# Residuals of a Macaron Mamba block: added by TensorE and copied out by ScalarE instead of added by VectorE, with two neighbours moved

## The chip, the cores and the metric

The kernel runs on one core of one Trainium2 chip. A core has TensorE (matmuls, results into PSUM), VectorE (DVE in the profile), ScalarE (ACT), GpSimd (POOL) and SyncE (SP, here only a queue of DMAs). Each engine takes its own instructions in the order in which the program writes them and waits for the others at semaphores. The metric is the device time of one execution in microseconds; lower is better. Everything is float32 except two masks in bfloat16.

## The reference

Sixteen sequences of 256 tokens and 128 features go through three residual steps.

```python
x = x + 0.5 * ffn(layernorm(x))      # first half step
x = x + ssm(layernorm(x))            # selective state space model
x = x + 0.5 * ffn(layernorm(x))      # second half step

# ffn: every linear layer quantizes input and weight to FP4 in blocks of 16
h = silu(fp4_linear(x, w_gate)) * fp4_linear(x, w_up);  return fp4_linear(h, w_down)

# ssm: 256 channels, 16 states
xi, z = split(x @ in_proj_w.T);  xc = silu(conv4(xi) + conv_b)
dt_raw, B, C = split(xc @ x_proj_w.T);  dt = softplus(dt_raw @ dt_proj_w.T + dt_proj_b)
dA = exp(dt * A);  dBx = dt * xc * B
h_t = dA_t * h_(t-1) + dBx_t;  y = sum over states of h * C   # the scan
return ((y + xc * D) * silu(z)) @ out_proj_w.T
```

## The kernel before

All engines run the same loop over iterations `i`. In iteration `i` the 16 states of sequence `i` are scanned, in eight chunks `c` of two states `j`. Around the scans lie the other stages of other sequences: the front of the state space model of sequence `i+1` (norm, convolution, `dt`), its back end for sequence `i-1` (`k.tail`), and one feed-forward pass (`k.head`, `k.body`, `k.end`, one iteration apart) that holds two token tiles of a sequence's first half step and two tiles of another one's second half step. So a full iteration has all of them, the first and last ones only some. Up to iteration -1 no state is scanned, and after iteration 15 only feed-forward work is left. The order on every engine is written out by hand.

What touches the change:

- `scan_state(k, c, j)` (L711) is VectorE's scan of one state. It reads `dA`, which ScalarE fills with two exponentials (`dA(k, c, j)`, L463). Most of these go into two PSUM buffers `dA_ps` that are used in turn, so that filling one waits for the scan before the last one. Five states use buffers in SBUF.
- `hC` (L368) is GpSimd's product of a finished chunk with `C`. TensorE sums it over states (`sum_states`, L878).
- `dBx` (L691) is VectorE's product for the next chunk.
- At the end of chunk 6 VectorE makes three residuals: `fx` (L782), output of the state space model in `g_ps` plus `x1`, `yo` (L790), half of the second feed-forward result in `f_ps` plus `fx`, which is the kernel's output, and `x1` (L793), the same for the first half step. The last two sit behind one semaphore, `down_ps`, and are announced by `f_res`.
- `x1` is normalised next: statistics on VectorE (`p_bn`, `p_mv`, L667 and L672), scale and shift on GpSimd (L349 to L355), the product on ScalarE (`p_n`, L483).
- `dt` is summed from three terms in `a_ps` by TensorE (L1005), copied by ScalarE (L569), and multiplied with `xc` by VectorE (`dtx_ps`, L805). The next sequence's `dBx` need it.
- `h_q` (L613 and L617) are the two VectorE steps that round the hidden layer. L613 reads `h_m`, which ScalarE makes from `h_xn` (L430), and `h_xn` itself.
- TensorE turns `x_xn` (L1020) so that ScalarE can copy it to `xqT` (L572), which stands ahead of L430 on ScalarE.

Of the kernel before, what the change touches and what calls it, by code (L numbers as in the profile page):

```python
# [11 lines left out]
def macaron_mamba_kernel(nc, x, in_proj_w, conv_w, conv_b, x_proj_w, dt_proj_w, dt_proj_b, A_log, D, out_proj_w,  # L12
# [47 lines left out]
    with ctx:  # L60
        def sb(name, shape, dt=FP32):
            return ctx.enter_context(nc.sbuf_tensor(name, shape, dt))
# [29 lines left out]
        minus_ident = sb("minus_ident", [P, P])  # L92
        minus_half = sb("minus_half", [P, NT])
# [326 lines left out]
        def _(act):  # L420
# [79 lines left out]
            def iteration(k):  # L500
# [63 lines left out]

                dA(k, 6, 0)
                dA(k, 6, 1)
                if k.prep:
                    act.wait_ge(S["dt_sum"], pr)
                    nc.scalar.copy(dt[1 - par][:], a_ps[:]).then_inc(S["dt_ok"], 1)  # L569
# [3 lines left out]
                dA(k, 7, 0)  # L573
# [18 lines left out]
        def _(dve):  # L592
# [26 lines left out]
            def weights():  # L619
# [35 lines left out]
                nc.vector.tensor_scalar(minus_ident[:], ident[:], -1.0, None, ALU.mult).then_inc(S["dtw_ok"], 1)  # L655
                dve.wait_ge(S["wt_sb"], NH)
# [58 lines left out]
            def iteration(k):  # L715
# [63 lines left out]
                if k.tail:  # L779

                    dve.wait_ge(S["o_ps"], tails(i))
                    nc.vector.tensor_tensor(fx[n][:, TS:NT, :], g_ps[:, 0:TS * DM].rearrange("p (t d) -> p t d", d=DM),  # L782
                                            x1[(n - 1) % RING][:], ALU.add).then_inc(S["x2_ok"], 1)
                if k.end:

                    ea, eb = k.end
                    dve.wait_ge(S["down_ps"], feeds(i - 3))
                    if eb == NT:
                        wait_past(dve, "y_out", 16 * (i - 5))
                        last = nc.vector.scalar_tensor_tensor(yo[n % 2][:], f_ps[:, TS:NT, :], 0.5,  # L790
                                                              fx[(n - 3) % RING][:, TS:NT, :], ALU.mult, ALU.add)
                    if ea == 0:
                        last = nc.vector.scalar_tensor_tensor(x1[(n + 2) % RING][:], f_ps[:, 0:TS, :], 0.5,  # L793
                                                              fx[(n - 3) % RING][:, 0:TS, :], ALU.mult, ALU.add)
                    last.then_inc(S["f_res"], 1)
# [28 lines left out]
        def _(pe):  # L824
# [25 lines left out]
            def others():  # L850
# [10 lines left out]
                pe.wait_ge(S["dtw_ok"], NH + 2)  # L861
# [40 lines left out]
            def iteration(k):  # L902
# [72 lines left out]
                if k.tail:  # L975
                    pe.wait_ge(S["y3_evac"], tails(i))
                    for t in range(TS):
                        for hh in range(NH):
                            last = nc.tensor.matmul(g_ps[:, t * DM:(t + 1) * DM], y3T[:, hh, t * P:(t + 1) * P],  # L979
# [84 lines left out]
```

## Time and profile before

| | |
|---|---|
| three runs | 808.81, 806.52, 808.57 us, median 808.57 us |
| the profiled execution | 807.56 us, of which the span from first to last instruction is 805.8 us |
| VectorE busy | 719.3 us, 89% |
| TensorE, matmuls busy | 581.8 us, 72% |
| GpSimd busy | 564.2 us, 70% |
| ScalarE busy | 524.9 us, 65% |
| TensorE's mean granted clock | 0.852 of full |

The span has three parts. Up to about 81 us weights are prepared and the pipeline fills. From there to about 754 us VectorE scans. The rest is the last feed-forward work. Busy times are means over these parts, so that they don't tell which engine is waited for in each of them; the rows below do.

### The profile page before, as it was taken

The numbers are of one execution on the slowest core, as the hardware profiler recorded it, in microseconds if no ns is written. First come the engines' busy times: TensorE is split into PE (matmuls) and PEld (weight loads), VectorE is DVE, ScalarE is ACT, GpSimd is POOL, SyncE is SP. The second block draws the span as 40 slices with busy tenths as digits, with TensorE's granted clock in tenths as the row PEclk, the third lists the DMA queues.
The fourth block names the chain that finished last, engine by engine and source line by source line (L and its number), as shares of the span: only waits on it lengthen the run. The fifth ranks groups of instructions, "written<-read, shape, count | busy, mean of one in ns | idle before, by whom it ended". The sixth has DMA issues, their size and how long they took to land. (4 is left out here: it accounts for less than half of the span.)

```text
span 805.8 us, 9317 instructions
## 1 busy us (share of the span) xinstructions
PE 581.8 (72%) x2903; PEld 444.9 (55%) x2903; DVE 719.3 (89%) x1031; ACT 524.9 (65%) x1159; POOL 564.2 (70%) x382
## 2 busy tenths in 40 slices
PE   2577777778676768586787777785878868766565
PEld 1254556656564657465665556574756646556443
DVE  7334989999999999999999999999999999989733
ACT  3545767677767666767767676768676667664443
POOL 4331869686868687877778687778787787767532
PEclk9968878889898979899898989798989989787766
DMA  3005142333231513233322315132233224330000
GB/s 82 1 7 184 56 144 99 118 100 119 87 131 55 170 53 123 101 107 118 105 68 89 135 54 168 54 118 100 107 112 107 76 79 146 112 118 15 7 7 20
DMA packets 30060, 73.54 MB, mean 91 GB/s; under 512 B 3291, under 2 KB 13628, under 8 KB 30012
## 3 DMA queue, kind: packets, MB, share of 16 engines
q1 hardware_dynamic: 29024, 72.53, 26.9%
q10 hardware_dynamic: 988, 0.43, 0.2%
q8 instruction: 23, 0.38, 0.2%
q14 instruction: 25, 0.20, 0.1%
HBM read 70.33 MB, written 2.62 MB: 91 GB/s over the span
## 5 line engine op out<-in xcount | busy, mean ns | idle before, releaser
L368 POOL TENSOR_TENSOR hC<-hs,BC 128x1024 f32<-128x1024 f32 x128 | 359.6, 2809 | 30.0 <-DVE hs L711 29.3
L711 DVE TENSOR_TENSOR_SCAN hs<-dA_ps,dBx 128x512 f32<-128x512 f32 x176 | 211.4, 1209 | 6.0 <-ACT dA_ps L463 5.7
L463 ACT ACTIVATE dA_ps<-dt,negA 128x255 f32<-128x255 f32 x352 | 151.8, 467 | 53.5 <-DVE hs L711 53.2
L878 PE MATMUL y_ps<-ident,hC 128*128 128x128 f32 x1024 | 146.2, 290 | 16.3 <-POOL hC L368 16.1
L691 DVE TENSOR_TENSOR dBx<-BC,dtx_ps 128x1024 f32<-128x1024 f32 x128 | 152.8, 1194 | 0.0
L878 PEld LDWEIGHTS y_ps<-ident,hC 128*128 128x128 f32 x1024 | 127.4, 151 | 30.2 <-POOL hC L368 20.7
L711 DVE TENSOR_TENSOR_SCAN hs<-dA_sb,dBx 128x512 f32<-128x512 f32 x80 | 110.0, 1407 | 0.0
L892 PE MATMUL f_ps<-wguT,xqT 128*128 128x352 f32 x64 | 35.8, 651 | 62.5 <-ACT xc L521 62.5
L360 POOL TENSOR_TENSOR x_xn<-x_q,x_sc 128x256 f32<-128x256 f32 (+1 forms) x22 | 18.2, 829 | 80.6 <-DVE x_q L617 80.6
L899 PE MATMUL f_ps<-ident,h_xn 128*128 128x128 f32 (+1 forms) x128 | 24.6, 303 | 63.8 <-ACT hqT L498 50.9
L920 PE MATMUL a_ps<-nT,inT 128*128 128x256 f32 x256 | 70.4, 437 | 0.0
L463 ACT ACTIVATE dA_sb<-dt,negA 128x255 f32<-128x255 f32 x160 | 68.4, 496 | 0.0
L349 POOL TENSOR_TENSOR f_rstd<-f_mv,eps 128x2 f32<-128x2 f32 (+1 forms) x22 | 22.2, 1009 | 64.3 <-DVE f_mv L672 64.3
L920 PEld LDWEIGHTS a_ps<-nT,inT 128*128 128x128 f32 x256 | 59.3, 232 | 11.9
L993 PE MATMUL f_ps<-wdT,hqT 128*128 128x128 f32 (+1 forms) x384 | 61.0, 326 | 2.7 <-ACT hqT L498 2.7
L993 PEld LDWEIGHTS f_ps<-wdT,hqT 128*128 128x128 f32 (+1 forms) x384 | 57.2, 236 | 5.5 <-ACT hqT L498 5.1
L892 PEld LDWEIGHTS f_ps<-wguT,xqT 128*128 128x128 f32 x64 | 15.4, 271 | 72.2 <-ACT zs L517 64.8
L899 PEld LDWEIGHTS f_ps<-ident,h_xn 128*128 128x128 f32 (+1 forms) x128 | 14.8, 142 | 72.5 <-ACT hqT L498 55.7
L360 POOL TENSOR_TENSOR h_xn<-h_q,h_sc 128x704 f32<-128x704 f32 (+1 forms) x22 | 42.6, 1935 | 7.9 <-DVE h_q L617 7.9
L569 ACT COPY dt<-a_ps 128x512 f32<-128x512 f32 x16 | 9.4, 587 | 56.5 <-PE a_ps L1005 56.5
L360 POOL TENSOR_TENSOR h_xn<-h,h_inv 128x704 f32<-128x704 f32 (+1 forms) x22 | 42.6, 1934 | 2.8 <-DVE h_inv L607 2.6
L914 PE MATMUL f_ps<-inT,nT 128*128 128x256 f32 x64 | 31.0, 636 | 16.8 <-ACT nT L584 16.7
(144 smaller groups left out, 1194.3 us busy)
## 6 DMA issues: line engine op xcount, KB each, us to landing
BC<-bc_rows SPq DMA_DIRECT2D x64, 1024.0 KB, 6.0
fx<-in_L_attn_x_dram SPq DMA_DIRECT2D x16, 128.0 KB, 2.1
out_dram<-yo SPq DMA_DIRECT2D x16, 128.0 KB, 1.9
bc_rows<-bc SPq DMA_DIRECT2D x16, 32.0 KB, 1.5
in_raw<-in_L_attn_in_proj_w_dram ACTq DMA_DIRECT2D x1, 256.0 KB
sg<-in_L_ffn_w_down_dram SPq DMA_DIRECT2D x1, 176.0 KB, 4.0
sg<-in_L_ffn_w_gate_dram SPq DMA_DIRECT2D x1, 128.0 KB, 3.6
sg<-in_L_ffn_w_up_dram SPq DMA_DIRECT2D x1, 128.0 KB, 3.9
```

The source lines that it names most:

```text
L349: nc.gpsimd.tensor_tensor(rs[:, a:b], mv[:, a:b, 1], eps[:, a:b], ALU.add).then_inc(S[name + "_var"], 1)
L360: nc.gpsimd.tensor_tensor(blocks(dst), blocks(src), per_block(scale, nb), ALU.mult).then_inc(S[done], 1)
L368: nc.gpsimd.tensor_tensor(hC[b][:], hs[b][:], C.unsqueeze(2).to_broadcast([P, CN, NH, L]), ALU.mult).then_inc(S["hC_ok"], 1)
L463: last = nc.scalar.activation(dst[:, hh, 1:L], dt[p][:, hh, 1:L], ACT.Exp, scale=negA[:, hh, s:s + 1])
L691: nc.vector.tensor_tensor(dBx[c % 2][:], BC[g][:, 0, at:at + CN, :].unsqueeze(2).to_broadcast([P, CN, NH, L]), dtx_ps[:].unsqueeze(1).to_b ...
L711: nc.vector.tensor_tensor_scan(hs[s][:, j].rearrange(flat), dA.rearrange(flat), dBx[c % 2][:, j].rearrange(flat), 0.0, ALU.mult, ALU.add). ...
L878: last = nc.tensor.matmul(y_ps[:, t, hh * P:(hh + 1) * P], hC[c % RING][:, j, hh, t * P:(t + 1) * P], ident[:], is_transpose=True, start=F ...
L892: nc.tensor.matmul(g[:, 0:FI], lhsT, wguT[:, 0, :], start=True, stop=True)
L899: last = nc.tensor.transpose(hidden_banks[q][0:rows, t * P:(t + 1) * P], h_xn[:, t, r:r + rows], ident[:])
L914: last = nc.tensor.matmul(f_ps[:].rearrange(flat)[:, t * DI:(t + 1) * DI], nT[:, TAPS - 1 + t * P:TAPS - 1 + (t + 1) * P], inT[:, NH * TAP ...
L920: last = nc.tensor.matmul(a_ps[:, hh, :], inT[:, hh * TAPS + q, :], nT[:, q:q + L], start=(q == 0), stop=(q == TAPS - 1))
L993: last = nc.tensor.matmul(f_ps[:, t, :], hqT[0:rows, q, t * P:(t + 1) * P], wdT[0:rows, q, :], start=(q == 0), stop=(q == NF - 1))
```

## The change

VectorE's three additions are gone. TensorE adds each residual as one more matmul of the accumulation: the identity times `x1` in `g_ps`, and a new constant `two_ident`, twice the identity, times `fx` in `f_ps`, since that sum is halved on its way out. ScalarE then copies `g_ps` to `fx`, and `f_ps` with a scale of 0.5 to `x1` and `yo`. On ScalarE the copy of `fx` stands ahead of `dA(k, 6, 0)`, the other two behind `dA(k, 6, 1)`, and `dA(k, 7, 0)` moves from behind the copies of `dt` and `xqT` to ahead of them. On TensorE `sum_states(k, 3)` moves from ahead of the `dt` sum to behind it.

```diff
@@ ScalarE
+                if k.tail:
+                    act.wait_ge(S["o_ps"], tails(i))
+                    nc.scalar.copy(fx[n][:, TS:NT, :], g_ps[:, 0:TS * DM].rearrange("p (t d) -> p t d", d=DM)
+                                   ).then_inc(S["x2_ok"], 1)
                 dA(k, 6, 0)
                 dA(k, 6, 1)
+                if k.end:
+
+                    ea, eb = k.end
+                    act.wait_ge(S["down_ps"], feeds(i - 3))
+                    if ea == 0:
+                        last = nc.scalar.activation(x1[(n + 2) % RING][:], f_ps[:, 0:TS, :], ACT.Copy, scale=0.5)
+                    if eb == NT:
+                        wait_past(act, "y_out", 16 * (i - 5))
+                        last = nc.scalar.activation(yo[n % 2][:], f_ps[:, TS:NT, :], ACT.Copy, scale=0.5)
+                    last.then_inc(S["f_res"], 1)
+                dA(k, 7, 0)
                 if k.prep:
                     act.wait_ge(S["dt_sum"], pr)
                     nc.scalar.copy(dt[1 - par][:], a_ps[:]).then_inc(S["dt_ok"], 1)
                 if k.head:
                     act.wait_ge(S["x_trans"], feeds(i - 1))
                     nc.scalar.copy(xqT[:, ha * P:hb * P], u_ps[:, ha * P:hb * P]).then_inc(S["x_evac"], 1)
-                dA(k, 7, 0)
@@ VectorE
-                if k.tail:
-
-                    dve.wait_ge(S["o_ps"], tails(i))
-                    nc.vector.tensor_tensor(fx[n][:, TS:NT, :], g_ps[:, 0:TS * DM].rearrange("p (t d) -> p t d", d=DM),
-                                            x1[(n - 1) % RING][:], ALU.add).then_inc(S["x2_ok"], 1)
-                if k.end:
...
-                    last.then_inc(S["f_res"], 1)
                 scan_state(k, 6, 1)
@@ TensorE
-                            last = nc.tensor.matmul(g_ps[:, t * DM:(t + 1) * DM], y3T[:, hh, t * P:(t + 1) * P],
-                                                    opT[:, hh, :], start=(hh == 0), stop=(hh == NH - 1))
+                            nc.tensor.matmul(g_ps[:, t * DM:(t + 1) * DM], y3T[:, hh, t * P:(t + 1) * P],
+                                             opT[:, hh, :], start=(hh == 0), stop=False)
+                        last = nc.tensor.matmul(g_ps[:, t * DM:(t + 1) * DM], ident[:], x1[(k.n - 1) % RING][:, t, :],
+                                                start=False, stop=True)
...
+                        last = nc.tensor.matmul(f_ps[:, t, :], two_ident[:], fx[(k.n - 3) % RING][:, t, :],
+                                                start=False, stop=True)
                     last.then_inc(S["down_ps"], 1)
 
 
-                sum_states(k, 3)
                 if k.prep:
...
+
+                sum_states(k, 3)
```

On ScalarE, in a full iteration, from the third copy of the hidden layer on, the program had this order (`hqT` is the transposed hidden layer; `dA_ps0` and `dA_ps1` are the two PSUM buffers):

```order
L498 COPY hqT<-f_ps 96x512
L463 ACTIVATE dA_ps0<-dt1,negA 128x255 x2
L463 ACTIVATE dA_ps1<-dt1,negA 128x255 x2
L569 COPY dt0<-a_ps 128x512
L572 COPY xqT<-u_ps 128x512
L463 ACTIVATE dA_ps0<-dt1,negA 128x255 x2
L430 ACTIVATE h_m<-h_xn 128x1408
```

With the change the same stretch of ScalarE's order reads:

```order
L499 COPY hqT<-f_ps 96x512
L568 COPY fx1<-g_ps 128x256
L464 ACTIVATE dA_ps0<-dt1,negA 128x255 x2
L464 ACTIVATE dA_ps1<-dt1,negA 128x255 x2
L577 ACTIVATE x1_3<-f_ps 128x256
L580 ACTIVATE yo_1<-f_ps 128x256
L464 ACTIVATE dA_ps0<-dt1,negA 128x255 x2
L585 COPY dt0<-a_ps 128x512
L588 COPY xqT<-u_ps 128x512
L431 ACTIVATE h_m<-h_xn 128x1408
```

Three copies came in, and the third pair of exponentials now stands ahead of the copy of `dt`.

On TensorE, in the same full iteration, from the sum of chunk 2 to the turning of `x_xn`, the order was:

```order
L878 MATMUL y_ps<-ident,hC2 128x128 x8
L993 MATMUL f_ps<-wdT,hqT 128x128 x12
L878 MATMUL y_ps<-ident,hC3 128x128 x8
L1005 MATMUL a_ps<-sp_lost,minus_ident 128x512
L1005 MATMUL a_ps<-sp_ln,ident 128x512
L1005 MATMUL a_ps<-sp_relu,ident 128x512
L878 MATMUL y_ps<-ident,hC0 128x128 x8
L1020 MATMUL u_ps<-ident,x_xn 128x128 x4
```

With the change it is:

```order
L877 MATMUL y_ps<-ident,hC2 128x128 x8
L994 MATMUL f_ps<-wdT,hqT 128x128 x3
L996 MATMUL f_ps<-fx2,two_ident 128x128
L994 MATMUL f_ps<-wdT,hqT 128x128 x3
L996 MATMUL f_ps<-fx2,two_ident 128x128
L994 MATMUL f_ps<-wdT,hqT 128x128 x3
L996 MATMUL f_ps<-fx2,two_ident 128x128
L994 MATMUL f_ps<-wdT,hqT 128x128 x3
L996 MATMUL f_ps<-fx2,two_ident 128x128
L1007 MATMUL a_ps<-sp_lost,minus_ident 128x512
L1007 MATMUL a_ps<-sp_ln,ident 128x512
L1007 MATMUL a_ps<-sp_relu,ident 128x512
```

Four matmuls came in ahead of the `dt` sum and one sum over states went behind it. Every matmul of L993 and L1005 leaves two records in the trace.

## Rows read from the trace of the kernel before

**Rows 1.** VectorE in time order, full iteration: start us, us, what [idle before].

```profile
452.02 0.42 DVE L782 TENSOR_TENSOR fx<-g_ps,x 128x256 f32<-128x256 f32 x1
...
452.68 0.41 DVE L793 SCALAR_TENSOR_TENSOR x<-f_ps,fx 128x256 f32<-128x256 f32 x1
453.01 1.21 DVE L711 TENSOR_TENSOR_SCAN hs<-dA_ps,dBx 128x512 f32<-128x512 f32 x1
...
454.74 0.15 DVE L672 BATCH_NORM_AGGREGATE p_mv<-p_bn 128x2 f32<-128x6 f32 x1
454.81 0.68 DVE L805 TENSOR_TENSOR dtx_ps<-a_ps,xc 128x512 f32<-128x512 f32 x1
455.61 1.22 DVE L711 TENSOR_TENSOR_SCAN hs<-dA_ps,dBx 128x512 f32<-128x512 f32 x1
...
457.86 2.38 DVE L613 SCALAR_TENSOR_TENSOR h_q<-h_m,h_xn 128x1408 f32<-128x1408 bf16 x1
```

**Rows 2.** GpSimd in time order, same iteration.

```profile
451.48 2.59 POOL L360 TENSOR_TENSOR h_xn<-h,h_inv 128x1408 f32<-128x1408 f32 x1
454.97 0.20 POOL L349 TENSOR_TENSOR p_rstd<-p_mv,eps 128x2 f32<-128x2 f32 x1 [0.91 <-DVE p_mv L672]
...
456.40 2.36 POOL L368 TENSOR_TENSOR hC<-hs,BC 128x1024 f32<-128x1024 f32 x1
```

**Rows 3.** ScalarE in time order, same iteration.

```profile
449.11 0.87 ACT L463 ACTIVATE dA_ps<-dt,negA 128x255 f32<-128x255 f32 x2 [1.92 <-DVE hs L711]
452.91 0.59 ACT L569 COPY dt<-a_ps 128x512 f32<-128x512 f32 x1 [2.92 <-PE a_ps L1005]
454.22 0.59 ACT L572 COPY xqT<-u_ps 128x512 f32<-128x512 f32 x1 [0.72 <-PE u_ps L1020]
...
455.51 1.36 ACT L430 ACTIVATE h_m<-h_xn 128x1408 bf16<-128x1408 f32 x1
...
464.12 0.87 ACT L463 ACTIVATE dA_ps<-dt,negA 128x255 f32<-128x255 f32 x2 [2.23 <-DVE hs L711]
```

**Rows 4.** TensorE in time order, same iteration and into the next.

```profile
446.51 2.91 PE L993 MATMUL f_ps<-wdT,hqT 128*128 128x128 f32 x24
...
449.25 1.04 PE L878 MATMUL y_ps<-ident,hC 128*128 128x128 f32 x8
450.13 1.02 PE L1005 MATMUL a_ps<-sp_lost,minus_ident 128*128 128x512 f32 x2
...
489.70 0.64 PE L899 MATMUL f_ps<-ident,h_xn 128*96 128x128 f32 x4 [2.71 <-ACT hqT L498]
```

**Rows 5.** Groups by line, shapes apart: ScalarE's copy of 128x256 out of PSUM.

```profile
L584 ACT COPY nT<-a_ps 128x256 f32<-128x256 f32 x16 | 5.6, 352 | 0.5 <-PE a_ps L1035 0.5
```

**Rows 6.** VectorE in time order, two iterations with less feed-forward work.

```profile
114.59 1.22 DVE L711 TENSOR_TENSOR_SCAN hs<-dA_ps,dBx 128x512 f32<-128x512 f32 x1 [0.88 <-ACT dA_ps L463]
...
711.85 0.70 DVE L805 TENSOR_TENSOR dtx_ps<-a_ps,xc 128x512 f32<-128x512 f32 x1 [2.11 <-ACT dt L569]
```

**Rows 7.** VectorE's waits: who waited for whom, us in total, times, longest.

```profile
DVE yo L790 <- PE f_ps L993: 15.4, 4, 6.8
...
DVE x L793 <- PE f_ps L993: 6.2, 2, 3.3
```

**Rows 8.** TensorE and ScalarE in time order, last feed-forward passes.

```profile
763.97 1.64 PE L979 MATMUL g_ps<-opT,y3T 128*128 128x128 f32 x8 [1.22 <-ACT y3T L537]
...
766.50 2.93 PE L993 MATMUL f_ps<-wdT,hqT 128*128 128x128 f32 x12 [0.46 <-ACT hqT L498]
...
793.32 0.79 ACT L430 ACTIVATE h_m<-h_xn 128x704 bf16<-128x704 f32 x1 [1.90 <-POOL h_xn L360]
```

**Rows 9.** TensorE in time order, the down projection of a later full iteration.

```profile
621.28 4.42 PE L993 MATMUL f_ps<-wdT,hqT 128*128 128x128 f32 x24
```

**Rows 10.** Stretches: us, busy us of PE, PEld, DVE, ACT, POOL (instructions), clock, DMA.

```profile
270.00:630.00 360.00, 274.66 (x1479) 213.25 (x1479) 356.74 (x462) 248.99 (x545) 281.73 (x163) 0.89 0.30 100
750.00:806.00 56.00, 33.74 (x124) 24.41 (x124) 24.27 (x52) 22.27 (x42) 18.93 (x21) 0.63 0.04 10
```

More of the change, by code:

```diff
@@ L92, in macaron_mamba_kernel @@
         minus_ident = sb("minus_ident", [P, P])
+        two_ident = sb("two_ident", [P, P])
         minus_half = sb("minus_half", [P, NT])
@@ L655, in weights @@
                 nc.vector.tensor_scalar(minus_ident[:], ident[:], -1.0, None, ALU.mult).then_inc(S["dtw_ok"], 1)
+                nc.vector.tensor_scalar(two_ident[:], ident[:], 2.0, None, ALU.mult).then_inc(S["dtw_ok"], 1)
                 dve.wait_ge(S["wt_sb"], NH)
@@ L778, in iteration @@
                 dBx_chunk(k, 7)
-                if k.tail:
-                    dve.wait_ge(S["o_ps"], tails(i))
-                    nc.vector.tensor_tensor(fx[n][:, TS:NT, :], g_ps[:, 0:TS * DM].rearrange("p (t d) -> p t d", d=DM),
-                                            x1[(n - 1) % RING][:], ALU.add).then_inc(S["x2_ok"], 1)
-                if k.end:
[L786 to L794, printed above, removed]
-                    last.then_inc(S["f_res"], 1)
                 scan_state(k, 6, 1)
@@ L860, in others @@
                 pe.wait_ge(S["wt_sb"], TURNED)
-                pe.wait_ge(S["dtw_ok"], NH + 2)
+                pe.wait_ge(S["dtw_ok"], NH + 3)
             def sum_states(k, c):
@@ L992, in iteration @@
                         for q, (_, rows) in enumerate(FCH):
-                            last = nc.tensor.matmul(f_ps[:, t, :], hqT[0:rows, q, t * P:(t + 1) * P], wdT[0:rows, q, :],
-                                                    start=(q == 0), stop=(q == NF - 1))
+                            nc.tensor.matmul(f_ps[:, t, :], hqT[0:rows, q, t * P:(t + 1) * P], wdT[0:rows, q, :],
+                                             start=(q == 0), stop=False)
+                        last = nc.tensor.matmul(f_ps[:, t, :], two_ident[:], fx[(k.n - 3) % RING][:, t, :],
+                                                start=False, stop=True)
                     last.then_inc(S["down_ps"], 1)
-                sum_states(k, 3)
                 if k.prep:
```

## The prediction

> **What bounds the kernel now.** I read the stretches first: which engine has no idle time, and where. From 270 to 630 us VectorE is busy for 356.7 of 360 us, TensorE for 275 and ScalarE for 249 [rows 10]. So in the middle each VectorE instruction taken away is time, as long as nothing else that VectorE needs comes too late. In the last 56 us VectorE is busy for 24 us only, and TensorE's granted clock is 0.63 there, so mostly at the lower of its two levels [rows 10]. There the chain runs from engine to engine, and VectorE's residuals wait for the down projection L993: `yo` in four iterations, `x1` in two, the first ones of the program [rows 7]. So the change takes work from the engine that bounds the middle and puts work into the chain that bounds the ends.
>
> Next I read one full iteration on all engines, and ask at each instruction what held it. VectorE spends 452.02 to 453.01 on the three residuals, 0.99 us, then scans, makes the statistics `p_mv` (ready at 454.89), multiplies `dt` (454.81) and scans at 455.61 [rows 1]. The row to stop at is L613, 2.38 us from 457.86 to 460.24 [rows 1]. GpSimd's product `hC` runs from 456.40 to 458.76 [rows 2], and L613 ends 1.48 us after that. In the other full iterations the distance is also 1.5 us, though L613 takes anything from 2.0 to 2.6. I read this as L613 really needing 1.5 us and standing still until GpSimd is through. So its end is set by GpSimd, and GpSimd's `hC` is set by `p_mv`, for which it waited 0.91 us [rows 2]. The Trainium skill (SBUF — State Buffer, Who interferes with whom) says the same: VectorE with two SBUF inputs and GpSimd share a pair of ports, and whoever issues first keeps it for its whole instruction.
>
> **Removed from VectorE, full iteration.** The three residuals are 0.99 us. With them gone the scan starts at 452.02, `p_mv` is ready at 453.90 and the multiplication of `dt` can start at 453.82.
>
> **Is `dt` there by then?** L993's 24 records are 12 matmuls in 2.91 us, 0.24 each [rows 4]. Four more are 0.97. The sum over states that leaves the place ahead of the `dt` sum took 449.25 to 450.13, 0.88 [rows 4]. So the `dt` sum starts 0.09 later, and the copy of `dt`, which was at 452.91 for 0.59 [rows 3], ends at 453.6. VectorE comes at 453.82: no wait, with 0.2 to spare.
>
> **The copies on ScalarE.** A copy of this size out of PSUM takes 0.35 [rows 5]. With the scale of 0.5 the trace has none. Its bounds are nothing above the plain copy, and the 0.41 that VectorE's own residual took [rows 1]; I take 0.35, the nearest row. L993 ends at 446.51 + 2.91 + 0.97 = 450.4, `x1` and `yo` are out at 451.1, and the statistics want `x1` at 453.15: 2 us of cover. The moved pair of exponentials (0.87, as the pair at 449.11) follows until 452.0, ahead of the copy of `dt`, where ScalarE idled 2.92 us before [rows 3]. So these cost nothing. The copy of `fx` stands ahead of the pair for chunk 6, which is filled long before its scan. The two extra matmuls of L979 end in the 2.71 us in which TensorE waited for ScalarE at 489.70 [rows 4]. Without that cover they would cost 0.5 us.
>
> **What is late next.** `dA` of the first state of chunk 7 is now ready at 452.0, so the scan at 455.61 can start right after the multiplication of `dt`, at about 454.45: 1.15 us earlier, 0.99 for the residuals and the rest for the wait for ScalarE. L613 would then be ready at 456.7. But the sum over states is now ahead of the turning of `x_xn`, so `xqT` is copied 0.97 later, at 455.2, and `h_m`, which has lost the 0.87 pair ahead of it, starts at 455.6 and ends at 457.0 [rows 3]. And GpSimd's `hC` starts not 0.99 but 0.9 earlier, since GpSimd waited for only 0.91 [rows 2]: it ends at 457.86. So L613 ends at 459.35. The full iteration gains 0.9 us, and both the earlier scan and the later `h_m` vanish in GpSimd's time. ScalarE waited 2.23 us for VectorE at 464.12 [rows 3]. It now has 2.23 - 0.9 - 0.1 = 1.2 left, so its loop does not bind.
>
> There are nine such iterations (residuals at 274 to 628 us): 9 x 0.9 = 8.1 us.
>
> **The seven other iterations that scan.** In three (109, 669, 708 us) VectorE waits 0.88 for `dA` of chunk 7 behind the copy of `dt` [rows 6], and for `dt` too, up to 2.11 [rows 6]. Residuals gone there only lengthen that wait for `dt`; what counts is that the 0.88 goes and that the `dt` sum moves by 0.88 less the added matmuls (0.5 to 1.0). I take 0.9 to 1.4, 3.4 for the three. In four (148, 188, 230, 747 us) two residuals go, 0.33 each, 2.7 in all with a little for the wait at `dA`. Sum 6.1. The middle gives 14.2 us.
>
> **The ends.** At 766.50 L993 is 6 matmuls in 2.93 us, 0.49 each: twice the middle's, so the lower level [rows 8]. Two more in each of six passes [rows 7] are 6 x 0.98 = 5.9. L979 takes 1.64 for four matmuls [rows 8], two more are 0.8, in the one last pass that has them. On ScalarE `h_m` at 793.32 [rows 8] ran while L993 did; now it stands behind the copy of `yo`, which waits for L993: I take 0.6 for what is no longer hidden. The new constant is 0.1 once. Sum 7.4. Lower bound: all these at the higher level, 6 x 0.48 + 0.4 + 0.4 = 3.7. Upper bound, with the whole 0.79 of `h_m` twice and the copies in the chain of six passes at 0.35: 10.
>
> **Sum.** 807.56 - 14.2 + 7.4 = 800.8 us for an execution like the profiled one. The median of the runs is 1.0 above that execution, its lowest run 1.0 below. I say 801.
>
> **Rivals.**
> - *VectorE's whole gain is kept or more* (0.08). If VectorE reached L613 before GpSimd began `hC`, L613 would take 1.5 and gain 0.9 on top of 1.15, 2.0 in each of nine: 807.56 - 18 - 6.1 + 7.4 = 790.9. If GpSimd simply doesn't hold it, 1.15 each: 798.6. Against it: L613 is ready at 457.0 and `hC` begins at 455.5. By the Trainium skill's rule named above, issue order alone decides, so the distance of 1.5 us between those two is what would have to turn round.
> - *The middle gives half* (0.14). The freed time goes into waits for `dt` or for ScalarE, which has more copies and 1.2 us of slack by my count. Then 807.56 - 7.1 + 7.4 = 807.9, no change. For it: the `dt` sum is spare by 0.2 only. Against: a `dt` late by up to 1 us still hides behind `hC`.
> - *Slower: TensorE falls to the lower level in the down projection* (0.10). Place: L993 of full iterations, now 16 matmuls instead of 12. At 0.49 they take 7.8 instead of 3.9, `dt` is 3.9 late, 1.1 of it is covered (0.2, and 0.9 until `hC` ends), so each such iteration loses 2.8 against the sum above. The kernel is slower than before from three on; five give 800.8 + 14 = 814.8. For it: at 621.28 the 24 records took 4.42 instead of 2.91 [rows 9]. Against: that is one of the nine, and more matmuls give TensorE less idle time. The Trainium skill (TensorE: Matmul & The Clock Gate) ties the granted clock to the array's activity; by that the ends would cost nearer 3.7 than 7.4, and the time would be 797.
>
> **How the numbers follow.** My forecast has 0.68, with 797 to 804.5 for itself from the bounds of the ends. The rivals have 0.08, 0.14 and 0.10. What a measurement of this kernel can tell from no change is about 0.3%, 2.4 us. Faster by more: 0.66 of the forecast, 0.08, and 0.04 of the half case: 0.78. Within: 0.02 and 0.10, 0.12. Slower: 0.10. The range that leaves out 2 in 10 is 796 to 807.5: it takes in the half case nearly whole, and leaves out most of the first rival and the slow one.
>
> **What the profile after would show.** No VectorE instruction between the `dBx` of chunk 7 and the scan; full iterations 0.9 us shorter; the scan of chunk 7's first state with no wait for `dA`; L613 still ending 1.5 us after GpSimd's `hC`, and no shorter than now; no wait at the multiplication of `dt` in full iterations; ScalarE's wait at the first `dA` after it down from 2.2 to about 1.2; L993 at 16 and 8 matmuls with 0.24 and 0.49 each; the last 56 us some 5 us longer. I am wrong if `dt` comes over 1 us later than VectorE, if ScalarE never waits for VectorE's scans any more, or if the ends cost more than the middle gives.

## The result, and the profile after

| | before | after |
|---|---|---|
| median | 808.41 us | 793.74 us |
| lowest to highest of four runs | 806.52 to 808.81 | 792.98 to 794.50 |
| the profiled execution | 807.56, span 805.8 | 794.50, span 792.7 |
| TensorE's mean granted clock in it | 0.852 | 0.879 |

After over before is 0.9823 (95% interval 0.9804 to 0.9842): 14.7 us faster, where 7.6 were forecast. The direction was right, and the time fell 2.3 us below the range.

To find the place, I cut both traces at the sixteen starts of L744 (L760 after), VectorE's product `y`, one in each iteration that scans. The 13.1 us between the two spans lie as follows.

| stretch | before | after | gain | forecast |
|---|---|---|---|---|
| start of the program, read at the first `dtx` (77.27 and 78.91 us) | | | -1.64 | in the -7.4 |
| nine full iterations | 397.15 | 389.82 | 7.33 | 8.1 |
| three short ones (109, 669, 708 us) | | | 1.54, 0.83, 3.73 | 3.4 in all |
| four others (148, 188, 230, 747 us) | | | 2.68 | 2.7 |
| last stretch, after the sixteenth `y` | 46.9 | 48.30 | -1.4 | in the -7.4 |

So two terms are off: one short iteration gained 3.73 where 0.9 to 1.4 stood, and the ends cost 3.0 where 7.4 stood.

**A full iteration.** VectorE, GpSimd, ScalarE and TensorE of the iteration that answers to [rows 1 to 4], by start, duration in us, engine, line, operation and in brackets the wait ahead of it:

```profile
446.80 1.22 DVE L727 TENSOR_TENSOR_SCAN hs<-dA_ps,dBx 128x512 f32<-128x512 f32 x1
...
448.59 0.67 DVE L804 TENSOR_TENSOR dtx_ps<-a_ps,xc 128x512 f32<-128x512 f32 x1
449.18 1.21 DVE L727 TENSOR_TENSOR_SCAN hs<-dA_ps,dBx 128x512 f32<-128x512 f32 x1
450.30 1.20 DVE L707 TENSOR_TENSOR dBx<-BC,dtx_ps 128x1024 f32<-128x1024 f32 x1
451.67 2.40 DVE L628 SCALAR_TENSOR_TENSOR h_q<-h_m,h_xn 128x1408 f32<-128x1408 bf16 x1 [0.18 <-ACT h_m L431]
```
```profile
446.25 2.58 POOL L361 TENSOR_TENSOR h_xn<-h,h_inv 128x1408 f32<-128x1408 f32 x1
448.79 0.19 POOL L350 TENSOR_TENSOR p_rstd<-p_mv,eps 128x2 f32<-128x2 f32 x1
...
450.22 2.36 POOL L369 TENSOR_TENSOR hC<-hs,BC 128x1024 f32<-128x1024 f32 x1
```
```profile
447.60 0.59 ACT L585 COPY dt<-a_ps 128x512 f32<-128x512 f32 x1 [0.92 <-PE a_ps L1007]
449.78 0.59 ACT L588 COPY xqT<-u_ps 128x512 f32<-128x512 f32 x1 [1.60 <-PE u_ps L1024]
450.26 1.38 ACT L431 ACTIVATE h_m<-h_xn 128x1408 bf16<-128x1408 f32 x1
...
457.94 0.87 ACT L464 ACTIVATE dA_ps<-dt,negA 128x255 f32<-128x255 f32 x2 [1.29 <-DVE hs L727]
```
```profile
441.18 0.90 PE L994 MATMUL f_ps<-wdT,hqT 128*128 128x128 f32 x6
441.91 0.39 PE L996 MATMUL f_ps<-fx,two_ident 128*128 128x128 f32 x2
...
444.82 1.02 PE L1007 MATMUL a_ps<-sp_lost,minus_ident 128*128 128x512 f32 x2
```

The scan at 449.18 follows the multiplication of `dt` with no wait. The step named L613 before is L628 now. It ends at 454.07, 1.49 after `hC` ended at 452.58: the distance of [rows 1, 2]. GpSimd's wait of 0.91 for `p_mv` is gone, its queue is full, and ScalarE's wait at 457.94 is 1.29, from 2.23 [rows 3]. An added matmul (two records) takes 0.22 to 0.23 from its start to the next one's, where 0.24 was forecast.

**In four of the nine `dt` is late.** Such an iteration:

```profile
361.80 0.70 DVE L804 TENSOR_TENSOR dtx_ps<-a_ps,xc 128x512 f32<-128x512 f32 x1 [0.73 <-ACT dt L585]
...
365.19 1.62 DVE L628 SCALAR_TENSOR_TENSOR h_q<-h_m,h_xn 128x1408 f32<-128x1408 bf16 x1 [0.46 <-ACT h_m L431]
```
```profile
353.41 1.49 PE L994 MATMUL f_ps<-wdT,hqT 128*128 128x128 f32 x6
...
356.54 0.83 PE L994 MATMUL f_ps<-wdT,hqT 128*128 128x128 f32 x6
```

The first half of this down projection ran at TensorE's lower level (1.49 for six records, at 353.41) and the second at the higher (0.83, at 356.54). `dtx` waits, and L628, which then comes after `hC`, takes 1.62. The iteration at 580 us is like it. In the two others (317 and 536 us) the whole projection was at the higher level, and `dt` still came 0.47 and 0.59 late. The one ahead of 317 us began so:

```profile
310.85 0.90 PE L994 MATMUL f_ps<-wdT,hqT 128*128 128x128 f32 x6
```

The level alone doesn't decide it: in three further full iterations part of the projection was at the lower level too, and `dt` was there in time. What differs is also when the projection began. Counted from L760 it was 13.1 to 13.4 us in those three, 14.4 in the late ones at 361 and 580 us, and 15.5 to 15.6 in the late ones at 317 and 536 us.

In all four L628 waits 0.46 for `h_m` as well, since the copy of `dt` stands ahead of the copy of `xqT` and of `h_m` on ScalarE. So in these four `h_m` is what L628 comes after, and no longer `hC`. They gained 0.84, 0.58, 0.72 and 0.49 us, the other five 0.92 to 0.97.

**Waits of VectorE** after (total, times, longest), the same view as [rows 7]. The `yo` and `x1` waits have moved to ScalarE and reach VectorE as waits for `h_m` and `x`.

```profile
DVE h_q L628 <- ACT h_m L431: 20.9, 11, 5.2
...
DVE dtx_ps L804 <- ACT dt L585: 9.4, 8, 2.8
DVE p_bn L683 <- ACT x L577: 8.7, 2, 4.6
```

**The last stretch**: three of the four passes of the down projection after, to be set against the 2.93 of [rows 8]. The fourth, at 786.37, is like the two before it.

```profile
751.17 0.94 PE L994 MATMUL f_ps<-wdT,hqT 128*128 128x128 f32 x6 [0.46 <-ACT hqT L499]
...
752.84 0.39 PE L996 MATMUL f_ps<-fx,two_ident 128*128 128x128 f32 x2
765.21 1.65 PE L994 MATMUL f_ps<-wdT,hqT 128*128 128x128 f32 x6 [0.46 <-ACT hqT L499]
...
768.36 0.63 PE L996 MATMUL f_ps<-fx,two_ident 128*128 128x128 f32 x2
775.95 1.58 PE L994 MATMUL f_ps<-wdT,hqT 128*128 128x128 f32 x6 [0.46 <-ACT hqT L499]
```

A pass with its two added matmuls takes 3.78 (765.21 to 768.99) at the lower level, 0.85 more than before; 0.98 was forecast. But the first takes 2.06 (751.17 to 753.23), less than before without them, since TensorE was at its higher level there.

**Stretches.** Length, each engine's busy time, and TensorE's granted clock (third number from the end), before and then after: the iteration at 708 us, and the last stretch after. In the iteration the clock is 0.89 instead of 0.76.

```profile
689.91:729.24 39.33, 25.91 (x131) 20.06 (x130) 36.26 (x49) 26.71 (x59) 28.34 (x17) 0.76 0.32 111
```
```profile
679.85:715.45 35.60, 24.64 (x141) 19.56 (x139) 35.48 (x47) 27.45 (x61) 28.38 (x17) 0.89 0.33 123
...
744.40:792.70 48.30, 28.20 (x128) 21.20 (x127) 16.39 (x35) 20.90 (x42) 11.95 (x13) 0.78 0.04 12
```

### The profile page after: what moved, and what is told of

Same layout as the page of the kernel before. It is cut to its first block and busy times, and to the rows that moved or that the text cites. A ratio compares the mean times of both kernels' runs of the same rounds, so it can differ in the third digit from the quotient of the medians.

```text
span 792.7 us, 9694 instructions
## 1 busy us (share of the span) xinstructions
PE 585.5 (74%) x3095; PEld 459.7 (58%) x3095; DVE 702.0 (89%) x984; ACT 540.2 (68%) x1207; POOL 564.1 (71%) x382
## 5 line engine op out<-in xcount | busy, mean ns | idle before, releaser
L464 ACT ACTIVATE dA_ps<-dt,negA 128x255 f32<-128x255 f32 x352 | 151.7, 467 | 44.8 <-DVE hs L727 44.4
L877 PE MATMUL y_ps<-ident,hC 128*128 128x128 f32 x1024 | 139.9, 285 | 14.6 <-POOL hC L369 14.6
L877 PEld LDWEIGHTS y_ps<-ident,hC 128*128 128x128 f32 x1024 | 124.3, 148 | 26.5 <-POOL hC L369 16.9
L891 PE MATMUL f_ps<-wguT,xqT 128*128 128x352 f32 x64 | 33.5, 614 | 56.7 <-ACT xc L522 56.7
L994 PE MATMUL f_ps<-wdT,hqT 128*128 128x128 f32 (+1 forms) x384 | 71.2, 336 | 2.7 <-ACT hqT L499 2.7
L919 PE MATMUL a_ps<-nT,inT 128*128 128x256 f32 x256 | 68.7, 429 | 0.0
L994 PEld LDWEIGHTS f_ps<-wdT,hqT 128*128 128x128 f32 (+1 forms) x384 | 64.6, 248 | 5.1 <-ACT hqT L499 4.9
L919 PEld LDWEIGHTS a_ps<-nT,inT 128*128 128x128 f32 x256 | 57.4, 224 | 10.9
L628 DVE SCALAR_TENSOR_TENSOR h_q<-h_m,h_xn 128x704 f32<-128x704 bf16 (+1 forms) x22 | 34.6, 1573 | 21.0 <-ACT h_m L431 20.9
L891 PEld LDWEIGHTS f_ps<-wguT,xqT 128*128 128x128 f32 x64 | 13.5, 242 | 65.0 <-ACT zs L518 58.9
L774 DVE TENSOR_TENSOR h<-sg,up 128x704 f32<-128x704 f32 (+1 forms) x22 | 26.7, 1212 | 17.0 <-ACT up L492 17.0
```

Source lines behind the costliest of these rows:

```text
L464: last = nc.scalar.activation(dst[:, hh, 1:L], dt[p][:, hh, 1:L], ACT.Exp, scale=negA[:, hh, s:s + 1])
L628: nc.vector.scalar_tensor_tensor(q, m, ROUND_HALF, xn, ALU.max, ALU.add).then_inc(S[name + "_t"], 1)
L774: nc.vector.tensor_tensor(h[:, ba:bb], sg[:, ba:bb], up[:, ba:bb], ALU.mult).then_inc(S["h_ready"], 1)
L877: last = nc.tensor.matmul(y_ps[:, t, hh * P:(hh + 1) * P], hC[c % RING][:, j, hh, t * P:(t + 1) * P], ident[:], is_transpose=True, start=F ...
L891: nc.tensor.matmul(g[:, 0:FI], lhsT, wguT[:, 0, :], start=True, stop=True)
L919: last = nc.tensor.matmul(a_ps[:, hh, :], inT[:, hh * TAPS + q, :], nT[:, q:q + L], start=(q == 0), stop=(q == TAPS - 1))
```

## The experiments

Eleven kernels. The kernel before, run beside them, had medians of 807.7 to 808.4. The last three columns are of the one profiled run of each kernel, and the clock is TensorE's granted clock in the iteration at 708 us. "Nine full" is the length of the nine full iterations, 397.15 before and 389.82 after.

| kernel | median | over before, interval | nine full | iteration at 708 us, clock | last stretch |
|---|---|---|---|---|---|
| before | 808.4 | | 397.15 | 39.33, 0.76 | 46.9 |
| changed | 793.74 | 0.9804 to 0.9842 | 389.82 | 35.60, 0.89 | 48.3 |
| 1 two moves alone | 802.26 | 0.9905 to 0.9953 | 397.21 | 36.11, 0.88 | 47.0 |
| 2 residuals alone | 811.15 | 1.0031 to 1.0064 | 394.82 | 38.42, 0.77 | 51.1 |
| 3 no added matmuls | 793.56 | 0.9796 to 0.9855 | 388.65 | 36.37, 0.83 | 47.7 |
| 4 zero matmuls in before | 814.11 | 1.0050 to 1.0107 | 397.55 | 38.89, 0.81 | 50.5 |
| 5 both ends on VectorE | 791.87 | 0.9783 to 0.9815 | 390.00 | 35.61, 0.89 | 46.6 |
| 6 start on VectorE | 797.07 | 0.9828 to 0.9881 | 389.80 | 37.85, 0.80 | 51.2 |
| 7 sum moved back | 804.26 | 0.9954 to 0.9992 | 392.46 | 36.76, 0.87 | 51.3 |
| 8 dA moved back | 812.37 | 1.0036 to 1.0071 | 396.62 | 38.41, 0.77 | 51.1 |
| 9 hC first | 790.10 | 0.9756 to 0.9794 | 390.66 | 36.39, 0.88 | 48.3 |
| 10 ends and hC first | 791.69 | 0.9756 to 0.9815 | 390.63 | 35.59, 0.89 | 46.6 |
| 11 hC first in before | 803.67 | 0.9922 to 0.9957 | 395.56 | 38.33, 0.81 | 44.4 |

### 1. The two moves alone

The kernel before with

```diff
                 dA(k, 6, 1)
+                dA(k, 7, 0)
                 if k.prep:            # copy of dt
 ...
-                dA(k, 7, 0)
 ...
-                sum_states(k, 3)
                 if k.prep:            # dt sum
 ...
+                sum_states(k, 3)
```

> The kernel before with the two moves alone: dA of chunk 7's first state ahead of the copy of dt, and the dt sum ahead of the sum over states. Residuals stay on VectorE. Theory of the sum (forecast): in the full iterations the wait for dA, 0.2 to 0.5 us, goes but comes back as a longer L613, held by GpSimd; the three short iterations gain 0.9 to 1.4 each. So 808.4 - 3.5, 805 us, TensorE's clock as before, about 0.85. Rival (the reordering is what gave the surplus of 7 us): 801 or less, with the iteration whose residual was at 708 us 2 to 3 us shorter and no wait for dt in it.

802.26 us, between the forecast's 805 and the rival's 801. The nine full iterations are unchanged (397.21), as the prediction said of the earlier `dA`. VectorE arrives at L613 earlier and only stands there longer:

```profile
454.44 0.67 DVE L805 TENSOR_TENSOR dtx_ps<-a_ps,xc 128x512 f32<-128x512 f32 x1
...
457.27 2.61 DVE L613 SCALAR_TENSOR_TENSOR h_q<-h_m,h_xn 128x1408 f32<-128x1408 bf16 x1
...
708.71 0.67 DVE L805 TENSOR_TENSOR dtx_ps<-a_ps,xc 128x512 f32<-128x512 f32 x1
```

At 708.71 the 2.11 us wait for `dt` [rows 6] is gone, and that iteration is 3.22 shorter. But TensorE's granted clock in it is 0.88, and it was 0.76 before:

```profile
689.00:725.11 36.11, 24.54 (x133) 19.08 (x131) 36.03 (x49) 27.01 (x59) 28.38 (x17) 0.88 0.37 121
```

The `dt` sum begins 15.88 us into the iteration instead of 18.47. Of these 2.6 us the move of the sum over states accounts for 0.9. The down projection ahead of it begins 2.1 earlier (13.89 us in, instead of 15.98) and itself takes 0.4 longer, and no instruction of this iteration differs up to its start. So the 3.22 is the moves and the level together. In the table every kernel that has `dA` moved shows 0.80 to 0.89 there, and every kernel without it 0.76 to 0.81.

### 2. The residuals alone

The change without the two moves.

> The residual matmuls and the copies on ScalarE alone, both orders as before. By the forecast's sum 41 residuals of 0.33 us go from the middle, 13.5 us, less what the dt sum comes later for (four matmuls, 0.97 us, nothing moved from ahead of it), and the ends cost what they cost in the changed kernel, 3.1 us measured: 799 to 802 us. Theory 'clock': mean granted clock near 0.88, L993 of the pass after the last scan at the high level as in the changed kernel, 797 to 800. Rival 'order': the iteration at 708 us has its 2.1 us wait for dt again and the surplus is gone, 803 or more.

811.15 us, slower than before and than every theory gave, if nearest to the rival "order". VectorE is free 0.99 earlier, but the added matmuls make `dt` later, and `dA` of chunk 7 stands behind its copy:

```profile
453.40 0.70 DVE L804 TENSOR_TENSOR dtx_ps<-a_ps,xc 128x512 f32<-128x512 f32 x1
455.42 1.22 DVE L727 TENSOR_TENSOR_SCAN hs<-dA_ps,dBx 128x512 f32<-128x512 f32 x1 [1.32 <-ACT dA_ps L464]
456.56 1.20 DVE L707 TENSOR_TENSOR dBx<-BC,dtx_ps 128x1024 f32<-128x1024 f32 x1
457.67 1.62 DVE L628 SCALAR_TENSOR_TENSOR h_q<-h_m,h_xn 128x1408 f32<-128x1408 bf16 x1
```

The 1.32 at 455.42 takes the place of the work removed. The parts don't add up: the moves alone give 5.7 us, the residuals alone cost 3.2, both together give 14.7. In the profiled runs the nine full iterations show this plainly: nothing, 2.3 and 7.3. Another 2.8 lies in the last stretch (51.1 against 48.3), where kernel 2 and the changed kernel have the same instructions; by their rows that part is the level (experiments 7 and 8).

### 3. No added matmuls

The changed kernel, but TensorE adds nothing; the copies stay. The residual additions are thus left out of its result.

```diff
-                        last = nc.tensor.matmul(g_ps[:, ...], ident[:], x1[(k.n - 1) % RING][:, t, :],
-                                                start=False, stop=True)
 ...
-                        last = nc.tensor.matmul(f_ps[:, t, :], two_ident[:], fx[(k.n - 3) % RING][:, t, :],
-                                                start=False, stop=True)
```

> The changed kernel without the added matmuls: g_ps and f_ps are copied out without their residuals, which are left out of the result. Theory 'clock' (the added matmuls keep TensorE at its higher level): the ends lose the level again, mean clock down from 0.88 towards 0.85, the time is no better than the changed kernel's 793.7, within 2 us. Rival 'cost' (matmuls only cost): the six passes of the ends are shorter by 0.5 to 1 us each and the clock stays: 789 to 790 us.

793.56 us: the same as with them. All four passes at the end run at the lower level here (2.93 and 2.71), the granted clock of the last stretch is 0.64 where the changed kernel has 0.78, and it is only 0.6 us shorter. It also prices what ScalarE's copies in the place of VectorE's additions cost there: with the passes at the kernel before's levels and no added matmul, the last stretch is 0.75 longer than before (47.68 against 46.93); the forecast took 0.6.

### 4. Matmuls that add zero, in the kernel before

VectorE still adds; TensorE multiplies by a constant of zeros in the places of the added matmuls.

```diff
+                        last = nc.tensor.matmul(g_ps[:, ...], zero_w[:], x1[(k.n - 1) % RING][:, t, :], start=False, stop=True)
 ...
+                        last = nc.tensor.matmul(f_ps[:, t, :], zero_w[:], fx[(k.n - 3) % RING][:, t, :], start=False, stop=True)
```

> The kernel before with matmuls of the same number, shape and place as the change adds, but with an all-zero stationary matrix, so that they add zero; VectorE still adds the residuals, nothing is moved. Theory 'clock': mean clock up from 0.85 to about 0.88, some passes of the end at the high level, so that the cost at the ends is mostly paid back: 807 to 811 us. Rival 'cost': clock unchanged, the ends longer by 7.4 us as forecast and the dt sum late by 0.97 in every iteration, of which the full ones hide most: 815 to 818 us.

814.11 us, between the theories; the mean clock rose to 0.861 only. In full iterations the matmuls are hidden (397.55). The last stretch is 3.5 longer, and the iteration at 669 us 2.3 (41.30 instead of 38.97), where `dt` is waited for. Some 2.3 of the 3.5 is not the matmuls' own time: it is one set of gate and up projections at the lower level, as in experiments 7 and 8.

### 5 and 6. Residuals on VectorE where nothing is scanned

Kernel 5 is the changed one, except that iterations ahead of the first and behind the last sequence keep VectorE's additions, and TensorE adds nothing there. Kernel 6 does so only ahead of the first.

```diff
-                if k.end:                       # ScalarE's copies
+                if k.end and 0 <= k.i < NSEQ:   # kernel 6: if k.end and k.i >= 0
 ...
+                if k.end and not 0 <= k.i < NSEQ:   # VectorE's yo and x1, as before
```

> The changed kernel, but in the iterations that scan nothing (before the first and after the last sequence) the residuals stay on VectorE and TensorE has no added matmuls; only in the 16 that scan are they added by TensorE and copied by ScalarE. Theory A (the added matmuls at the ends are a plain cost, as the prediction's sum had it): 1.64 us come back ahead of the first y3, and the end after the last y3 gets shorter by the matmuls of three or four passes at 0.49 each, 3 to 4 us: 793.7 - 5 = 789 us. Theory B (at the ends they keep TensorE busy, and its granted clock pays them back, as the kernel without any of them showed, whose last stretch had a clock of 0.64 instead of 0.77 and the same time): 1.0 to 1.6 us come back at the start, the clock of the last 50 us falls to about 0.65 and the last stretch is as long as now or longer: 792 to 794 us. Deciding are the granted clock and the length of the stretch after the last y3, and the duration of the down projections in it.

> The changed kernel, but the down projection's residuals stay on VectorE in the iterations ahead of the first sequence alone; all others are as in the changed kernel. Both theories: the 1.64 us by which the changed kernel was late at the first y3 come back in part or whole (two passes with 2 added matmuls each, at 0.24 to 0.49, and a copy of 0.35): 792.1 us, between 791.5 and 793.5. By theory B (the end's matmuls are repaid by the clock) this is the best of the four; by theory A it is 3 to 4 us behind the one that keeps VectorE's residuals at both ends.

Kernel 5: 791.87 us, between the theories. It is 0.6 shorter at the start and 1.7 at the end, with the last stretch's clock down to 0.68. What was removed would be 3.4 at the end by the lower level alone (four passes at 0.85). Its gate and up projections between the second and third pass ran at the lower level (1.54, 1.38, 1.38 and 1.20), which took about 2.3 back. Kernel 6 has a median of 797.07 and missed its forecast; its five runs are 791.72, 793.80, 797.07, 797.37 and 797.44, with mean clocks of 0.879, 0.873, 0.866, 0.866 and 0.866. Its profiled run was 2.95 us ahead of the changed kernel at the first `y` (kernel 5, with the same instructions up to there, 0.60; part of kernel 6's second pass ran at the higher level, 2.09 instead of 2.93), and lost more than that again at 708 us and at the end, where both kernels' instructions are the same. The iteration at 708 us in it:

```profile
691.82 1.28 PE L1006 MATMUL f_ps<-wdT,hqT 128*128 128x128 f32 x6
...
693.33 1.49 PE L1006 MATMUL f_ps<-wdT,hqT 128*128 128x128 f32 x6
```
```profile
677.27:715.12 37.85, 27.44 (x142) 21.66 (x140) 35.45 (x46) 27.41 (x61) 28.32 (x17) 0.80 0.31 116
```

In the changed kernel the same matmuls were at the higher level:

```profile
693.78 0.83 PE L994 MATMUL f_ps<-wdT,hqT 128*128 128x128 f32 x6
...
699.03 0.70 DVE L804 TENSOR_TENSOR dtx_ps<-a_ps,xc 128x512 f32<-128x512 f32 x1
```

At the lower level `dtx` waited 2.32 for `dt`, and the iteration took 2.25 more. This is the price of the level in one place.

### 7 and 8. One move undone

The changed kernel with `sum_states(k, 3)` ahead of the `dt` sum again (7), and with `dA(k, 7, 0)` behind the copies of `dt` and `xqT` again (8).

```diff
+                sum_states(k, 3)      # kernel 7, ahead of the dt sum
 ...
-                sum_states(k, 3)
```
```diff
-                dA(k, 7, 0)           # kernel 8
                 if k.prep:            # copy of dt
 ...
                 if k.head:            # copy of xqT
 ...
+                dA(k, 7, 0)
```

> The changed kernel with one move undone: the sum over states of chunk 3 stands ahead of the dt sum again. dt is then 0.88 us later than in the changed kernel. Theory A (the iteration ahead of the short one gained 3.7 us because the dt sum moved): in full iterations dtx waits some 0.9 to 1.5 us for dt, of which what GpSimd's hold on L613 covers (up to 1) costs nothing, 0 to 0.5 each; the iteration between 664 and 704 us loses most of its surplus, 1 to 3 us, with a wait of dtx for dt of 1 to 2 us and a lower granted clock; time 796 to 801 us. Theory B (the surplus comes from dA being ahead of the copy of dt, and from residuals gone): 793.5 to 795.5, hardly a change, and that iteration stays at 35.6 us.

> The changed kernel with the other move undone: dA of the first state of chunk 7 is filled behind the copies of dt and xqT again. Theory A (each of the two moves is needed, since without this one every lateness of dt is passed on to the scan of chunk 7): scans of chunk 7 wait for dA, 0.9 us or more in most of the iterations; in full ones part of it is hidden behind GpSimd's hold on L613; 16 iterations at 0.2 to 0.6 us: 797 to 803 us. Theory B (the move gives nothing in full iterations, as the prediction had it, since GpSimd ends later anyway): only the three short ones lose 0.9 each, 796.4 us.

Both lose more than either theory gave: 804.26 and 812.37 us. In kernel 7 `dtx` waits for `dt` 15 times, 20.5 us (9.4 in the changed kernel). In kernel 8 the scan of chunk 7 waits for `dA` 16 times, 23.5 us, and the nine full iterations keep 0.5 of their 7.3 us. ScalarE and VectorE there:

```profile
454.90 0.59 ACT L584 COPY dt<-a_ps 128x512 f32<-128x512 f32 x1 [1.71 <-PE a_ps L1007]
457.08 0.58 ACT L587 COPY xqT<-u_ps 128x512 f32<-128x512 f32 x1 [1.60 <-PE u_ps L1024]
457.56 0.88 ACT L464 ACTIVATE dA_ps<-dt,negA 128x255 f32<-128x255 f32 x2
```
```profile
458.47 1.22 DVE L727 TENSOR_TENSOR_SCAN hs<-dA_ps,dBx 128x512 f32<-128x512 f32 x1 [1.35 <-ACT dA_ps L464]
...
460.72 1.62 DVE L628 SCALAR_TENSOR_TENSOR h_q<-h_m,h_xn 128x1408 f32<-128x1408 bf16 x1
```

The sum moved behind the `dt` sum delays the turning of `x_xn`, so ScalarE waits 1.60 for it, and `dA` stands behind that wait. With neither move (kernel 2) the scan waits for `dA` as well, 15 times and 15.8 us. So the move of `dA` is needed once the residuals are gone, and the move of the sum makes it more so. Both kernels also had the long last stretch, 2.8 to 3.0 more than the changed kernel's with the same instructions in it. Their first pass was at the higher level, as the changed kernel's was (0.94 at 758.04 in kernel 7). The difference can be seen in the gate and up projections between the second and third pass, of kernel 7, then of the changed one and of the kernel before:

```profile
758.04 0.94 PE L994 MATMUL f_ps<-wdT,hqT 128*128 128x128 f32 x6 [0.46 <-ACT hqT L499]
...
776.75 1.54 PE L891 MATMUL g_ps<-wguT,xqT 128*128 128x352 f32 x2 [0.46 <-ACT xqT L588]
...
780.43 1.38 PE L892 MATMUL a_ps<-wguT,xqT 128*128 128x352 f32 x2
```
```profile
769.86 0.86 PE L891 MATMUL g_ps<-wguT,xqT 128*128 128x352 f32 x2 [0.46 <-ACT xqT L588]
...
771.74 0.76 PE L892 MATMUL a_ps<-wguT,xqT 128*128 128x352 f32 x2
```
```profile
785.38 0.86 PE L892 MATMUL g_ps<-wguT,xqT 128*128 128x352 f32 x2 [0.46 <-ACT xqT L572]
```

Four such pairs at the lower level are 2.5 us. The kernel before had this set at the higher level. So of the 4.2 to 4.4 us by which the last stretch of kernels 2, 6, 7 and 8 is longer than before, about 2.5 is this set, and not the added matmuls.

### 9, 10 and 11. hC ahead of the normalization of p

If GpSimd's `hC` holds L613, then starting it earlier must free L613. One move on GpSimd, in the changed kernel (9), in kernel 5 (10) and in the kernel before (11):

```diff
-                    if c == 7 and k.norm:
-                        layer_norm(p_mv, p_rstd, p_shift, 0, TS, "p", norms(i))
 ...
                     if k.has_chunk(c - 1):
                         hC_chunk(k, c - 1)
+                    if c == 7 and k.norm:
+                        layer_norm(p_mv, p_rstd, p_shift, 0, TS, "p", norms(i))
```

> The changed kernel with one move more, on GpSimd alone: the product hC of chunk 6 stands ahead of the normalization of p (four small instructions, from 448.79 to 450.2 in the full iteration read), and not behind it. Theory A (L628, the 2.4 to 2.65 us addition into h_q, really needs 1.6 us and is held by hC): hC runs from about 448.9 to 451.2 instead of 450.22 to 452.58, L628 takes 1.62 and ends by 453.3 instead of 454.07: 0.5 to 0.8 us in those full iterations where it was held, 0 to 0.3 in those where it waited for h_m, less the 0.3 us by which p_n is later. Nine full iterations give 3 to 5 us: 789 to 791 us. Theory B (L628's length has another cause, or what comes behind it, hC's place on GpSimd or ScalarE, is the bound): L628 stays at 2.0 or more, or a new wait of the same length appears behind it: 793 to 796 us. Deciding are the duration of L628 and the interval of full iterations, now 43.49.

> The same move on top of the kernel whose residuals stay on VectorE in the iterations that scan nothing (791.9 us). By theory A 787 to 789 us, the fastest so far; by theory B 791.5 to 794.

> The kernel before with this move alone. There hC started at 456.40 behind the normalization of p, which waited for the statistics. Theory A: hC starts at about 454.3, as soon as the earlier product is through, and ends at 456.7, ahead of L613 at 457.86; L613 takes 1.5 to 1.6 instead of 2.0 to 2.6: 0.5 to 1.0 us in each of nine or ten full iterations, 800 to 803 us. Theory B: 807 to 809. If it gains, the prediction's reading of L613 holds without any of the changes.

790.10, 791.69 (786.37 to 794.56) and 803.67 us. By theory A kernel 10 was to take 787 to 789 and kernel 11 800 to 803, so both gained less. L613 in the kernel before (11), and GpSimd's product there:

```profile
453.04 2.36 POOL L368 TENSOR_TENSOR hC<-hs,BC 128x1024 f32<-128x1024 f32 x1 [0.23 <-DVE hs L711]
```
```profile
457.20 1.62 DVE L613 SCALAR_TENSOR_TENSOR h_q<-h_m,h_xn 128x1408 f32<-128x1408 bf16 x1
```

`hC` is through at 455.40, and L613 takes 1.62. So it does in all ten iterations that have it at full width, in all three kernels, where it was 2.01 to 2.60 before. The hold is shown. The gain is smaller than the hold: the nine full iterations of kernel 9 are no shorter than those of the changed kernel (390.66 against 389.82), though single ones are (42.50 instead of 43.49). In kernel 9 `dtx` waits for `dt` in five of the nine instead, 4.9 us in all (2.6 in the changed kernel), as here, behind a down projection of which half ran at the lower level:

```profile
619.18 0.70 DVE L804 TENSOR_TENSOR dtx_ps<-a_ps,xc 128x512 f32<-128x512 f32 x1 [1.80 <-ACT dt L585]
```

So theory A held for L628, and theory B for what came behind it. Kernel 9's time lies in A's range, but what it gained lies ahead of the nine (its profiled run was 4.2 us ahead by then, 2.4 of it at the first `y`) and it lost part of that behind them. Its median is the lowest of all, and its interval is wholly below the changed kernel's. Kernel 10 doesn't add to it. Kernel 11 gained 1.6 in the nine, where the scan of chunk 7 now waits up to 1.31 for `dA`, and 2.5 in the last stretch, where none of its instructions differ.

## Why the prediction was off

- **What bounds the middle: right in size, and in five of the nine full iterations in what L613 comes after.** 7.33 us measured, 8.1 forecast. The freed 0.99 is kept up to GpSimd's `hC`, the earlier `dA` alone gives nothing there (experiment 1), and L613 ends 1.5 after `hC` (experiments 9 to 11 show the hold by removing it). Alone it takes 1.62, a little more than the 1.5 of the prediction. The Trainium skill (SBUF — State Buffer, Who interferes with whom) has VectorE and GpSimd share SBUF ports; by that rule a product that starts first holds the other up, and the traces agree in both directions. L613 takes 1.62 alone and up to 2.67 beside an `hC` that started first. And an `hC` that starts 0.16 after VectorE's product `h` takes 3.65 instead of 2.36, here in the changed kernel and in every such place of all thirteen kernels:

```profile
435.43 1.59 DVE L774 TENSOR_TENSOR h<-sg,up 128x1408 f32<-128x1408 f32 x1
```
```profile
435.59 3.65 POOL L369 TENSOR_TENSOR hC<-hs,BC 128x1024 f32<-128x1024 f32 x1 [0.16 <-DVE hs L727]
```

- **"No wait at `dt`, with 0.2 to spare": wrong in four of nine.** It waited 0.47 to 0.79. In two of them half of L994 ran at the lower level, which is the rival "slower" in small; for the other two the 0.2 was counted too high, by 0.7 and 0.8, and the projection began 0.8 to 0.9 later in the iteration than in the one that the prediction read (14.7 us in). L628 then came behind `h_m` and not behind `hC`, a path that the sum held to be covered. More than half of the lateness was covered by `hC`, and the mean gain is 0.81 instead of 0.9.
- **The four others: right in size.** 2.68 against 2.7. At 148 us VectorE waited 0.91 for `dt`, which the sum didn't have, in place of the 0.88 for `dA` that went.
- **The three short ones: mis-sized, 3.4 against 6.1.** The iteration at 708 us gave 3.73 instead of 0.9 to 1.4. The prediction counted 0.88 for `dA` and some tenths for `dt`. The wait for `dt` of 2.11 [rows 6] went whole, and TensorE's clock in that iteration was 0.89 instead of 0.76. Experiment 6, with the same instructions as the changed kernel and a clock of 0.80, gets 1.48, near what was forecast. So the other 2.25 goes with the level, which the sum left as it was. Experiment 1, with the moves alone, gets 3.22 at a clock of 0.88, above the forecast as well.
- **The ends: mis-sized, 7.4 against 3.0.** This is the step that failed most. The sum had about 2.1 for the start, where the runs have 1.64, and 5.3 for the end, where they have 1.4. Single prices were near: two matmuls at the lower level cost 0.85 for 0.98, and ScalarE's copies 0.75 for 0.6 (experiment 3). What the sum had wrong is that everything at the ends stays at the level that it had before. In the changed kernel's profiled run three passes cost 0.85 more each, but the first, with two matmuls more, took 2.06 instead of 2.93, since all of it was at the higher level. It doesn't need added matmuls for that: in kernels 1 and 11, which have none, this pass was at the higher level too (1.60). The lower bound of 3.7 has the same gap: it moved only the added matmuls to the higher level. It can also go the other way: in experiments 2, 6, 7 and 8 the last stretch is 51.1 to 51.3, of which about 2.5 is a set of gate and up projections that had been at the higher level before. I had noted that the Trainium skill (TensorE: Matmul & The Clock Gate) ties the clock to activity, and gave it no weight in the sum; by it the time was 797. The trace agrees for direction only in part: the last stretch's clock rose from 0.65 to 0.78 with matmuls added and was 0.64 with all of them away (experiment 3), but it was 0.67 in kernel 6, which has the same matmuls there.
- **The rival "the middle gives half"** is the nearest to what happens when a move is missing (experiments 2, 7, 8): 811, 804 and 812 us, with waits for `dt` and `dA` and 2.8 to 3.0 us of level in the last stretch besides.

**Open.** Why TensorE is at one level or the other in a given place is not settled. Kernel 6 and the changed kernel have the same instructions from the first sequence on and differ by 2.25 and 2.9 us in two places. How much of the changed kernel's surplus of 7 us over the forecast would remain after a small change elsewhere is thus not known; its own four runs lay within 1.5 us of each other, but only one of them has a trace, so that the levels within the other three are not known. That the moves bring the higher level at 708 us is not shown either; the table's clocks only go with them.

## What to carry to other kernels

Taking work from the bounding engine pays only if what it next waits for is earlier too: here the same residual edit costs 3.2 us without two moves in the order and gives 8.5 with them (802.26 to 793.74), so price such edits together. By the rows of the last stretch some 2 to 2.5 us of either figure is the level of one set of projections. Where a matmul engine changes its clock level within the kernel, price a term at both levels in each place, and treat a difference of a few us as the level's until a run with the same instructions in that place says otherwise. An instruction whose duration varies between iterations is standing still for something: look for what runs beside it, and move that to prove it. Moving it gains only up to the next thing that is late, here `dt`, `dA` or `h_m`.

## What the runs showed of the hardware

- Added matmuls can cost nothing in time: with 0.22 each at the higher level and 0.42 at the lower, the changed kernel has 96 of them more than kernel 3 (L996 64, L980 32) and the same median (793.74 and 793.56). Its granted clock is 0.879 and not 0.853. The same matmuls with zeros in the kernel before came with 6 us more (814.11).
- Runs of one kernel fell into groups by the mean granted clock: of kernel 7's ten, six took 803.2 to 804.3 at 0.868 to 0.874, one 806.4 at 0.864 and three 808.3 to 808.4 at 0.858.
- ScalarE's copy of 128x256 out of PSUM takes 0.38 with a scale of 0.5 and 0.37 without: the scale costs nothing that can be seen.
- L613, a VectorE step with 1408 columns and two inputs in SBUF, takes 1.62 alone, and up to 2.67 when GpSimd's 1024-column product `hC` is under way; that `hC` takes 2.36. When VectorE's product `h` starts 0.16 ahead of `hC`, `h` keeps its 1.59 and `hC` takes 3.65. In both pairs the one that starts first is not slowed.
